# Narrower condition layers, the mixing load on ScalarE's queue, tile 1's values behind tile 0's scores, and half of tile 0's queries in float32r passes

## The chip, the cores and the metric

The kernel runs on 8 cores of one Trainium2 chip, four on each of two dies. Each core works on its own 8 of 64 batches, and no core talks to another. A core has TensorE (matrix products, PE in the profile; its weight loads are PEld), VectorE (DVE), ScalarE (ACT), GpSimd (POOL) and SyncE (SP), which here only issues transfers. ScalarE can issue transfers too. The engines run side by side and wait for one another at semaphores; each takes its own instructions in the order written. The metric is the device time of the slowest core in microseconds (us).

## The reference

Per batch there are 32 tokens (channels) of 512 features. Of one block of a network, this is what matters here:

```
att   = softmax(gelu(gelu(cond @ W0 + b0) @ W1 + b1) @ W2 + b2)    # 8 weights for each batch
h     = einsum('bk,koi->boi', att, weight) mixed over channels of x, + att @ bias_k
q     = (h @ Wq).reshape(B, S, 32, 16);  latent = h @ Wc           # 512 -> 64
k, v  = latent @ Wk, latent @ Wv;        rope on q and k
out   = softmax(q k^T / 4) v @ Wo;       x1 = x + out
x2    = x1 + ffn(grouped_conv(x1, 9 taps) + ctx + bias)            # ffn: W, gates, four small adapters
```

## The kernel before

A core's 8 batches are two tiles of four batches, 128 token rows each; t is 0 or 1 in every function. The program is written by hand, engine by engine: one list of calls for each, no scheduler. PSUM is eight banks of 128 x 512 floats, four for each tile, and they are used again from stage to stage.

First stage. `condition_mlp` computes the two gelu layers and the logits on TensorE. The columns of the condition are repeated 16 times (`PAD = P // B`), so each layer's product has 128 columns though only 8 are read. `keep_clock` issues products of a constant whose result nobody reads. ScalarE does gelu and exp, VectorE blends the eight kernels by the weights: `blend` multiplies 34 rows of 8 (32 kernel rows, one of ones that gives the sum, one that picks the token's own weight), `blend_sum` adds up, then reciprocal and `mix_blocks` give the block matrix `mix_blk`, per tile. GpSimd makes `bias_blk`. `channel_mix` on TensorE gives the hidden rows `hid`.

Second stage. `latent`, `keys` and `values` go over the latent vector. `queries` multiplies `hid` by `wq_sb`: for tile 0 in plain float32 in two halves of the depth (q = 0, 1 and q = 2, 3), for tile 1 in three float32r passes. A float32r operand holds the leading part of a number, so tile 1 is `hid_hi` by `wq_hi` (`queries_high`), `hid_hi` by `wq_lo` (`queries_rest`) and `hid_lo` by `wq_hi` (`queries_low`). ScalarE makes the high parts by a copy (`weight_high`, chunk by chunk, `hidden_high`), GpSimd the low parts by a subtraction (`weight_low`, L963; `hid_lo`, L986). In the profile `hid_hi` and `hid_lo` carry the names of the buffers they lie in, conv_hi and conv_lo. `rope_parts` and `rope` on VectorE turn k and q and need the cosines in `tables_sb`; `turn` and `turn_sum` transpose them on TensorE; `key_blocks` and `query_copy` on ScalarE bring them to SBUF. `scores` of a tile needs all its four key blocks and its query copy; then come softmax, `attend`, the output projection, convolution and feed-forward.

Loads. SyncE issues first, mixing, x_in, latent, wq (first half, `wq_in[0]`), tables, wq (second half, `wq_in[1]`), wo, late, wf, wlora in this order; ScalarE issues the condition's.

Of the kernel before, what the change touches and what calls it, by code (L numbers as in the profile page):

```python
# [9 lines left out]
B = BATCH // CORES  # L10
# [26 lines left out]
BLENDED = {"kernels": C, "sum": 1, "own_weight": 1}  # L37
MIXING = {"mix": (C + 2) * KMIX, "bias_rows": C, "own_batch": NB, "cw_t": C, "side": C, "quarter": HH}
# [18 lines left out]
def build(nc, first, condition, mixing, x_tok, latent_w, wq, tables, wo, late, wf, wlora, out):  # L57
# [10 lines left out]
    with ctx:  # L68
# [45 lines left out]
        mix_max, mix_inv = sb("mix_max", [P, T]), sb("mix_inv", [P, T])  # L114
        blended_cols, blended = columns(BLENDED)
        mix_prod, mix_all, mix_blk = sb("mix_prod", [P, T, blended, KMIX]), sb("mix_all", [P, T, blended]), sb("mix_blk", [P, T, NB, C])
        bias_own, bias_blk = sb("bias_own", [P, NB, C]), sb("bias_blk", [P, T, NB, C])
        mix_bias = sb("mix_bias", [P, T, P])
# [22 lines left out]
        hid_hi, hid_lo = conv_hi[:, 0, :, :], conv_lo[:, 0, :, :]  # L141
        g_max, g_sum, g_inv = sb("g_max", [P, T]), sb("g_sum", [P, T]), sb("g_inv", [P, T])
# [32 lines left out]
        def in_batches(a, t): return a[:, t, :, :].rearrange("m q (b o) -> m b q o", o=C)  # L175
        def half_columns(n): return slice(F // 2 * n, F // 2 * (n + 1))
# [4 lines left out]
        PAD = P // B  # L181
        def repeated(a, n): return a.unsqueeze(1).to_broadcast([a.shape[0], n, a.shape[1]])
        ps_mid1, ps_mid2 = bank(T - 1, A)[:, 0:P], bank(T - 1, BB)[:, 0:P]
# [19 lines left out]
        mix_prod_ready, mix_all_ready, mix_ready = sem("mix_prod_ready"), sem("mix_all_ready"), sem("mix_ready")  # L203
        bias_own_ready, bias_blk_ready = sem("bias_own_ready"), sem("bias_blk_ready")
# [60 lines left out]
        def _(pe):  # L265
# [5 lines left out]
            def condition_mlp():  # L271
# [8 lines left out]
                keep_clock(bank(0, A), 1, F // 2)  # L280
# [44 lines left out]
            def queries(n):  # L325
                pe.wait_ge(wq_in[n], 16)
                for q in range(NP // 2 * n, NP // 2 * (n + 1)):
                    mm = pe.matmul(ps_q(0), hid[:, 0, q, :], wq_sb[:, q, :], start=(q == 0), stop=(q == NP - 1))  # L328
                if n == 1:
                    mm.then_inc(q_mm, 1)  # L330

            def queries_high():
                pe.wait_ge(hid_hi_ready, 1)
                pe.wait_ge(val_ready, 2)
                for q in range(NP):
                    pe.wait_ge(wq_hi_ready, q + 1)
                    pe.matmul(ps_q(1), hid_hi[:, q, :], wq_hi[:, q, :], start=(q == 0), stop=False)

            def queries_rest():
                for q in range(NP):  # L340
                    pe.wait_ge(wq_lo_ready, q + 1)
                    pe.matmul(ps_q(1), hid_hi[:, q, :], wq_lo[:, q, :], start=False, stop=False)  # L342

            def queries_low():
                pe.wait_ge(hid_lo_ready, 1)
# [180 lines left out]
            queries(0)  # L526
# [3 lines left out]
            queries(1)  # L530
# [50 lines left out]
        def _(dve):  # L581
# [9 lines left out]
            weights_of = mixing_part("mix").rearrange("p (o k) -> p o k", k=KMIX)  # L591

            def blend(t):

                dve.wait_ge(weight_ready, t + 1)
                dve.tensor_tensor(mix_prod[:, t, :, :], weight[:, t, :].unsqueeze(1).to_broadcast([P, blended, KMIX]),
                                  weights_of, ALU.mult).then_inc(mix_prod_ready, 1)
# [5 lines left out]
            def mix_reciprocal(t):  # L603
                dve.wait_ge(mix_all_ready, t + 1)
                dve.reciprocal(mix_inv[:, t:t + 1], mix_all[:, t, blended_cols["sum"]]).then_inc(mix_inv_ready, 1)

            def mix_blocks(t):

                dve.wait_ge(mix_inv_ready, t + 1)
                dve.scalar_tensor_tensor(mix_blk[:, t, :, :],  # L610
                                         mix_all[:, t, blended_cols["kernels"]].unsqueeze(1).to_broadcast([P, NB, C]),
                                         mix_inv[:, t:t + 1],
                                         mixing_part("own_batch").unsqueeze(2).to_broadcast([P, NB, C]),
                                         ALU.mult, ALU.mult).then_inc(mix_ready, 1)
# [128 lines left out]
            for t in range(T):  # L743
                blend(t)
                blend_sum(t)
                mix_reciprocal(t)
                mix_blocks(t)
# [49 lines left out]
        def _(act):  # L797
# [20 lines left out]

            def hidden_high():
# [57 lines left out]
            act.dma_start(condition_sb[:, :], condition).then_inc(condition_in, 16)  # L877
            act.wait_ge(ones_set, 1)
# [7 lines left out]
            for t in range(T):  # L886
                act.wait_ge(mix_max_ready, t + 1)
                act.activation(weight[:, t, :], ps_logit(t), ACT.Exp, bias=mix_max[:, t:t + 1]).then_inc(weight_ready, 1)
# [13 lines left out]
            act.activation(wk_hi[:, :], wk_sb, ACT.Copy).then_inc(wk_hi_ready, 1)  # L902
# [191 lines left out]
```

## Time and profile before

| | |
|---|---|
| median of 3 runs | 59.08 us (59.08 to 59.18) |
| the profiled execution's own time | 58.96 us |
| its span on the slowest cores (0 and 6) | 57.1 us |
| spans of all cores | 56.9 to 57.1 us |
| TensorE busy, share of the span | 50.7 us, 89% |
| VectorE, ScalarE, GpSimd busy | 31.7, 29.4, 25.1 us |
| transferred | 6.53 MB |

The span goes from a core's first instruction to its last; the device time is 1.86 us longer than the longest span. All times inside the execution are counted from the start of the core's span. TensorE's share is an average: it is nearly always busy from 34 us on and has gaps ahead of that.

### The profile page before, as it was taken

The page shows a single profiled execution, that of the slowest core. Times are in us where ns is not written, and L with a number is a line of the kernel's source. Part 1 is how long each engine was busy: PE and PEld are TensorE (multiplying, and loading weights), DVE is VectorE, ACT ScalarE, POOL GpSimd, SP SyncE. Part 2 cuts the span into 40 slices and gives each one's busy share as a digit, 9 for nine tenths or more (in the row PEclk, how much of TensorE's full clock was granted, in tenths as well). Part 3 has the DMA queues.
Part 4 walks back from the last instruction along what each step waited for, and adds up shares of the span by engine and source line. Part 5 has one row for each costly group of instructions (what it writes and reads, how often), then busy time and mean ns, then how long its engine had stood idle before and what let it go on. Part 6 is the DMA issues. An engine that isn't in the chain of part 4 may idle for free.

```text
span 57.1 us, 1533 instructions; the slowest of 8 cores (56.9 to 57.1 us)
## 1 busy us (share of the span) xinstructions
PE 50.7 (89%) x640; PEld 38.8 (68%) x640; DVE 31.7 (55%) x71; ACT 29.4 (51%) x64; POOL 25.1 (44%) x25
## 2 busy tenths in 40 slices
PE   4999858999989999974989799999999999999910
PEld 1366617988346676663866566786798999999900
DVE  2000389785599590299699531858286332447530
ACT  1812910354979996995975890095502404243100
POOL 6900706999299991069980009019960000000000
PEclk9999999999999999999999999999999999999998
DMA  0784999899999996153000000000000000000252
GB/s 0 165 86 176 327 241 207 183 309 414 417 378 329 304 237 103 58 124 92 6 0 11 0 0 0 0 6 11 6 0 0 0 11 0 0 0 0 98 177 93
DMA packets 3431, 6.53 MB, mean 114 GB/s; under 512 B 382, under 2 KB 2430, under 8 KB 3168
## 3 DMA queue, kind: packets, MB, share of 16 engines
q1 hardware_dynamic: 2992, 6.10, 37.0%
q10 hardware_dynamic: 432, 0.33, 1.8%
q8 instruction: 5, 0.08, 0.7%
q14 instruction: 2, 0.02, 0.1%
HBM read 5.35 MB, written 0.52 MB: 103 GB/s over the span
## 4 chain that ended last, share of the span: by engine, by line
PE 53%; DMA 21%; DVE 11%; SPq 4%; ACT 3%; issue 3%
DMA tables_sb<-in_tables 21%; PE ps L473 10%; PE ps L450 4%; PE ps L439 4%; PE ps L445 4%; PE ps L489 4%; PE ps L483 4%; PE ps L494 4%; PE ps L328 3%; PE ps L387 3%; DVE prob L664 2%; DVE s_max L660 2%; PE ps L400 2%; PE ps L347 2%; PE ps L342 2%
## 5 line engine op out<-in xcount | busy, mean ns | idle before, releaser
L963 POOL TENSOR_TENSOR wf_lo<-wf_raw,wf_hi 128x548 fp32r<-128x548 f32 x4 | 5.4, 1356 | 7.2 <-ACT wf_hi L893 7.2
L967 POOL TENSOR_TENSOR wo_lo<-wo_raw,wo_hi 128x512 fp32r<-128x512 f32 x4 | 5.0, 1284 | 3.2 <-ACT wo_hi L897 3.2
L473 PE MATMUL ps<-late_sb,x_ph 128*128 128x128 f32 x48 | 5.8, 277 | 0.0
L473 PEld LDWEIGHTS ps<-late_sb,x_ph 128*128 128x128 f32 x48 | 5.6, 192 | 0.3 <-issue 0.2
L963 POOL TENSOR_TENSOR wq_lo<-wq_sb,wq_hi 128x512 fp32r<-128x512 f32 x4 | 5.0, 1278 | 1.2 <-ACT wq_hi L893 1.2
L269 PE MATMUL ps<-const-bfloat16-1.0 128*128 128x512 bf16 (+1 forms) x12 | 4.5, 503 | 0.8 <-PEq L1086 0.8
L827 ACT ACTIVATE k_blk<-ps,mixing_sb 128x512 f32<-128x512 f32 x8 | 4.9, 699 | 0.0
L328 PE MATMUL ps<-wq_sb,hid 128*128 128x512 f32 x8 | 3.8, 592 | 0.0
L982 POOL MEMSET val_blk<- 128x4352 f32 x1 | 3.7, 3721 | 0.0
L303 PE MATMUL ps<-mix_blk,x_in 128*128 128x128 f32 x16 | 2.5, 287 | 0.8 <-DVE mix_blk L610 0.8
L642 DVE TENSOR_TENSOR q_rot<-ps,tables_sb 128x512 f32<-128x512 f32 x2 | 1.4, 692 | 3.0 <-PE ps L347 2.4
L303 PEld LDWEIGHTS ps<-mix_blk,x_in 128*128 128x128 f32 x16 | 2.1, 191 | 1.3 <-DVE mix_blk L610 1.3
L660 DVE TENSOR_REDUCE s_max<-ps 128x16 f32<-128x512 f32 x4 | 2.7, 683 | 0.4 <-PE ps L400 0.4
L702 DVE TENSOR_TENSOR conv_lo<-ps,conv_hi 128x512 fp32r<-128x512 f32 x2 | 1.4, 691 | 2.9 <-ACT conv_hi L856 2.9
L400 PE MATMUL ps<-k_blk,q_t 64*32 64x128 f32 x128 | 2.3, 273 | 0.7 <-issue 0.7
L269 PEld LDWEIGHTS ps<-const-bfloat16-1.0 128*128 128x128 bf16 x12 | 1.4, 124 | 2.2 <-issue 1.9
L489 PE MATMUL ps<-wf_lo,conv_hi 128*128 128x292 f32 (+1 forms) x16 | 2.9, 302 | 0.0
L664 DVE TENSOR_TENSOR prob<-ps,s_max 128x512 f32<-128x512 f32 x4 | 2.8, 691 | 0.1
L411 PE MATMUL ps<-tables_sb,prob 128*128 128x128 f32 x16 | 2.4, 283 | 0.5 <-ACT prob L837 0.5
L837 ACT ACTIVATE prob<-prob 128x512 f32<-128x512 f32 x4 | 2.5, 626 | 0.6 <-DVE prob L664 0.6
L856 ACT ACTIVATE conv_hi<-ps 128x512 fp32r<-128x512 f32 x2 | 1.2, 598 | 3.1 <-PE ps L473 3.1
L483 PE MATMUL ps<-wf_hi,conv_hi 128*128 128x292 f32 (+1 forms) x16 | 2.8, 295 | 0.0
(122 smaller groups left out, 119.8 us busy)
## 6 DMA issues: line engine op xcount, KB each, us to landing
wf_raw<-in_wf SPq DMA_DIRECT2D x1, 1096.0 KB, 17.3
wq_sb<-in_wq SPq DMA_DIRECT2D x2, 512.0 KB, 11.5
wo_raw<-in_wo SPq DMA_DIRECT2D x1, 1024.0 KB, 13.7
val_blk<-val SPq DMA_DIRECT2D x8, 68.0 KB, 3.9
x_in<-in_x_tok SPq DMA_DIRECT2D x1, 512.0 KB, 6.7
latent_sb<-in_latent_w SPq DMA_DIRECT2D x1, 512.0 KB, 8.2
tables_sb<-in_tables SPq DMA_DIRECT2D x1, 336.0 KB, 11.9
out<-q_rot SPq DMA_DIRECT2D x2, 128.0 KB, 1.8
```

The source lines that it names most:

```text
L269: pe.matmul(acc[:, 0:width], busy[:, 0:P], busy[:, 0:width], start=True, stop=True)
L303: mm = pe.matmul(ps_hid(t)[:, q * P:(q + 1) * P], x_in[:, t, q * M:(q + 1) * M], mix_blk[:, t, :, :].rearrange("r b o -> r (b o)"), start= ...
L328: mm = pe.matmul(ps_q(0), hid[:, 0, q, :], wq_sb[:, q, :], start=(q == 0), stop=(q == NP - 1))
L473: mm = pe.matmul(ps_y(t)[:, b * P:(b + 1) * P], x1_ph[:, t, b, d:d + M], wconv[:, d, :], start=False, stop=(d == 2), skip_group_check=True)
L483: pe.matmul(ps_outer(t, n), conv_hi[:, t, q, :], wf_hi[:, q, outer_columns(n)], start=(q == 0), stop=False)
L489: pe.matmul(ps_outer(t, n), conv_hi[:, t, q, :], wf_lo[:, q, outer_columns(n)], start=False, stop=False)
L660: dve.tensor_reduce(s_max[:, t, own(half)], score_rows(t, half), AX.X, ALU.max).then_inc(s_max_ready, 1)
L664: dve.tensor_tensor(prob[:, t, own(half), :], score_rows(t, half), s_max[:, t, own(half)].unsqueeze(2).to_broadcast([P, SLOTS, C]), ALU.su ...
L827: act.activation(k_blk[:, t, e, :, :].rearrange("p c n -> p (c n)"), ps_tk(t), ACT.Copy, scale=mixing_part("quarter")[:, e:e + 1]).then_in ...
L963: pool.tensor_tensor(lo[:, n, :], raw[:, n, :], hi[:, n, :].bitcast(f32), ALU.subtract).then_inc(lo_ready, 1)
L967: pool.tensor_tensor(wo_lo[:, c, :], wo_raw[:, c, :], wo_hi[:, c, :].bitcast(f32), ALU.subtract)\
L982: pool.memset(val_blk[:, :, :, :, :], 0.0).then_inc(blocks_cleared, 1)
```

## The change

The two gelu layers' products have 32 columns in place of 128, and one `keep_clock` product between them is dropped. The mixing load is issued by ScalarE behind the condition's, and is no longer SyncE's second. The blend covers the 32 kernel rows only: the sum comes out of ScalarE's exp, the own weight from a product on GpSimd and a reduction on VectorE, and one reciprocal serves both tiles. Of tile 0's queries the second half (q = 2, 3) is done in float32r passes, so the parts of `wq` are made in the order 2, 3, 0, 1, and ScalarE waits for `wq_in[1]` ahead of all four. Tile 1's values move behind tile 0's scores. The diff, cut to its core:

```diff
-        PAD = P // B
+        PAD = C // B
+        SPLIT_FIRST, SPLIT_LAST = (2, 3), (0, 1)
+        hid_part_hi, hid_part_lo = conv_hi[:, 1, 0:NP // 2, :], conv_lo[:, 1, 0:NP // 2, :]
 # SyncE
-            sp.dma_start(mixing_sb[:, :], mixing).then_inc(mixing_in, 16)
 # TensorE
                 second_bias(0)
-                keep_clock(bank(0, A), 1, F // 2)
...
-            def queries(n):
-                pe.wait_ge(wq_in[n], 16)
-                for q in range(NP // 2 * n, NP // 2 * (n + 1)):
-                    mm = pe.matmul(ps_q(0), hid[:, 0, q, :], wq_sb[:, q, :], ...)
+            def queries_plain():          # q = 0, 1 as before
+            def queries_parts():
+                pe.wait_ge(hid_hi_ready, 1)
+                pe.wait_ge(hid_lo_ready, 1)
+                for n, q in enumerate(SPLIT_FIRST):
+                    pe.wait_ge(wq_hi_ready, n + 1)
+                    pe.matmul(ps_q(0), hid_part_hi[:, n, :], wq_hi[:, q, :], start=False, stop=False)
+                    pe.matmul(ps_q(0), hid_part_lo[:, n, :], wq_hi[:, q, :], start=False, stop=False)
+                for n, q in enumerate(SPLIT_FIRST):
+                    pe.wait_ge(wq_lo_ready, n + 1)
+                    mm = pe.matmul(ps_q(0), hid_part_hi[:, n, :], wq_lo[:, q, :], ...)
             queries_high()
             queries_rest()
-            values(1)
             turn(0, q_roped, q_rot, ps_tq(0), q_turned)
             queries_low()
             scores(0)
+            values(1)
             turn_sum(1, q_parts, q_rot, q_sin, ps_tq(1), q_turned)
 # ScalarE
             act.dma_start(condition_sb[:, :], condition).then_inc(condition_in, 16)
+            act.dma_start(mixing_sb[:, :], mixing).then_inc(mixing_in, 16)
...
             act.activation(wk_hi[:, :], wk_sb, ACT.Copy).then_inc(wk_hi_ready, 1)
+            hidden_part_high()
...
+            act.wait_ge(wq_in[1], 16)
+            weight_high(wq_sb, wq_hi, wq_hi_ready, SPLIT_FIRST)
             act.wait_ge(wq_in[0], 16)
-            weight_high(wq_sb, wq_hi, wq_hi_ready, range(0, 2))
-            act.wait_ge(wq_in[1], 16)
-            weight_high(wq_sb, wq_hi, wq_hi_ready, range(2, NP))
+            weight_high(wq_sb, wq_hi, wq_hi_ready, SPLIT_LAST)
             value_copy(0)
             key_blocks(0, range(HH))
             key_blocks(1, range(0, 3))
-            value_copy(1)
+            wo_high(0)
             query_copy(0)
             key_blocks(1, range(3, HH))
-            wo_high(0)
             wo_high(1)
             wo_high(2)
+            value_copy(1)
             query_copy(1)
 # VectorE
-            for t in range(T):
-                blend(t); blend_sum(t); mix_reciprocal(t); mix_blocks(t)
+            blend(0); mix_reciprocal(); blend_sum(0); own_inverse(); own_weight(); mix_blocks(0)
+            blend(1); blend_sum(1); mix_blocks(1)
 # GpSimd
+            pick_own()
             bias_blocks(0)
             bias_blocks(1)
             pool.memset(val_blk[:, :, :, :, :], 0.0).then_inc(blocks_cleared, 1)
-            for n in range(NP):
-                weight_low(wq_sb, wq_hi, wq_lo, wq_hi_ready, wq_lo_ready, n)
             pool.wait_ge(hid_hi_ready, 1)
+            pool.tensor_tensor(hid_part_lo, hid[:, 0, NP // 2:NP, :], hid_part_hi.bitcast(f32), ALU.subtract)...
+            for n, q in enumerate(SPLIT_FIRST + SPLIT_LAST):
+                pool.wait_ge(wq_hi_ready, n + 1)
+                pool.tensor_tensor(wq_lo[:, q, :], wq_sb[:, q, :], wq_hi[:, q, :].bitcast(f32), ALU.subtract)...
+            pool.wait_ge(hid_hi_ready, 2)
             pool.tensor_tensor(hid_lo, hid[:, 1, :, :], hid_hi.bitcast(f32), ALU.subtract).then_inc(hid_lo_ready, 1)
```

How TensorE's program reads from the turned keys of tile 0 to the scores of tile 0. Before (a row is one or several products, output first, then its operands, then the size of what is streamed and the count):

```order
L387 MATMUL ps<-tables_sb,k_rot 128x128 x4
L328 MATMUL ps<-wq_sb,hid 128x512 x2
L387 MATMUL ps<-tables_sb,k_rot 128x128 x4
L337 MATMUL ps<-wq_hi,conv_hi 128x512 x4
L342 MATMUL ps<-wq_lo,conv_hi 128x512 x4
L369 MATMUL ps<-tables_sb,lat 32x128 x16
L387 MATMUL ps<-tables_sb,q_rot 128x128 x4
L347 MATMUL ps<-wq_hi,conv_lo 128x512 x4
L400 MATMUL ps<-k_blk,q_t 32x128 x32
```

The same stretch now, up to the moved values:

```order
L398 MATMUL ps<-tables_sb,k_rot 128x128 x4
L336 MATMUL ps<-wq_hi,conv_hi 128x512
L337 MATMUL ps<-wq_hi,conv_lo 128x512
L336 MATMUL ps<-wq_hi,conv_hi 128x512
L337 MATMUL ps<-wq_hi,conv_lo 128x512
L340 MATMUL ps<-wq_lo,conv_hi 128x512 x2
L398 MATMUL ps<-tables_sb,k_rot 128x128 x4
L348 MATMUL ps<-wq_hi,conv_hi 128x512 x4
L353 MATMUL ps<-wq_lo,conv_hi 128x512 x4
L398 MATMUL ps<-tables_sb,q_rot 128x128 x4
L358 MATMUL ps<-wq_hi,conv_lo 128x512 x4
L411 MATMUL ps<-k_blk,q_t 32x128 x32
```

Two plain products (L328) have become six in float32r that read `wq_hi` and `wq_lo`, and the 16 values products (L369) stand no longer between the passes.

ScalarE's program from its first weight part on. Before:

```order
L893 ACTIVATE wq_hi<-wq_sb 128x512 x4
L816 ACTIVATE val<-ps 128x16x16 x2
L827 ACTIVATE k_blk<-ps,mixing_sb 128x512 x7
L816 ACTIVATE val<-ps 128x16x16 x2
L832 ACTIVATE q_t<-ps 128x512
L827 ACTIVATE k_blk<-ps,mixing_sb 128x512
L897 ACTIVATE wo_hi<-wo_raw 128x512 x3
L832 ACTIVATE q_t<-ps 128x512
```

And now:

```order
L921 ACTIVATE wq_hi<-wq_sb 128x512 x4
L838 ACTIVATE val<-ps 128x16x16 x2
L853 ACTIVATE k_blk<-ps,mixing_sb 128x512 x7
L925 ACTIVATE wo_hi<-wo_raw 128x512
L858 ACTIVATE q_t<-ps 128x512
L853 ACTIVATE k_blk<-ps,mixing_sb 128x512
L925 ACTIVATE wo_hi<-wo_raw 128x512 x2
L838 ACTIVATE val<-ps 128x16x16 x2
L858 ACTIVATE q_t<-ps 128x512
```

The first row keeps its place, but its first instruction now waits for the second half of wq; tile 1's value copies have gone from ahead of tile 0's query copy to ahead of tile 1's.

GpSimd's program now, between the bias blocks and the parts of wo:

```order
L985 TENSOR_TENSOR pick_prod<-weight,mixing_sb 128x16
L993 TENSOR_SCALAR bias_blk<-bias_own,picked,mix_inv 128x128 x2
L1018 MEMSET val_blk 128x4352
L1020 TENSOR_TENSOR conv_lo<-hid,conv_hi 128x256
L1023 TENSOR_TENSOR wq_lo<-wq_sb,wq_hi 128x512 x4
L1025 TENSOR_TENSOR conv_lo<-hid,conv_hi 128x512
```

The rows L985 and L1020 are new; the four subtractions of wq and the one of tile 1's hidden rows stand behind one another as before.

## Rows read from the trace of the kernel before

**Rows 1.** Span and mean granted clock of core 0.
```profile
core 0: 57.1 us, clock 0.997
```

**Rows 2.** Chain that ended last, core 0: start us, us, what.
```profile
3.07 11.89 DMA tables_sb<-in_tables
...
14.98 0.69 DVE k_rot L642
...
17.77 1.72 PE ps L328 x4
...
21.79 0.60 PE ps L369 x32
...
22.97 0.94 PE ps L347 x4
...
23.94 0.69 DVE q_rot L642
...
25.28 0.33 PE ps L378
...
27.11 1.18 PE ps L400 x63
...
33.70 1.21 PE ps L439 x4
```

**Rows 3.** Timeline of ScalarE, core 0: start, us, instruction, idle before.
```profile
14.65 1.16 ACT L893 ACTIVATE wq_hi<-wq_sb 128x512 fp32r<-128x512 f32 x2
16.23 1.15 ACT L893 ACTIVATE wq_hi<-wq_sb 128x512 fp32r<-128x512 f32 x2 [0.42 <-DMA wq_sb<-in_wq]
17.28 0.64 ACT L816 ACTIVATE val<-ps 128x256 f32<-128x256 f32 x2
17.81 4.16 ACT L827 ACTIVATE k_blk<-ps,mixing_sb 128x512 f32<-128x512 f32 x7
...
24.09 1.69 ACT L897 ACTIVATE wo_hi<-wo_raw 128x512 fp32r<-128x512 f32 x3
```

**Rows 4.** Timeline of GpSimd, core 0.
```profile
10.42 3.72 POOL L982 MEMSET val_blk<- 128x4352 f32 x1
15.38 5.00 POOL L963 TENSOR_TENSOR wq_lo<-wq_sb,wq_hi 128x512 fp32r<-128x512 f32 x4 [1.23 <-ACT wq_hi L893]
20.32 1.30 POOL L986 TENSOR_TENSOR conv_lo<-hid,conv_hi 128x512 fp32r<-128x512 f32 x1
```

**Rows 5.** Timeline of TensorE, core 0: the first stage, and one later pass.
```profile
0.78 2.72 PE L269 MATMUL ps<-const-bfloat16-1.0 128*128 128x512 bf16 x6 [0.78 <-PEq L1086]
3.29 0.63 PE L277 MATMUL ps<-first_sb 128*128 128x128 f32 x2
...
6.95 1.03 PE L269 MATMUL ps<-const-bfloat16-1.0 128*128 128x512 bf16 x4
...
19.69 1.17 PE L337 MATMUL ps<-wq_hi,conv_hi 128*128 128x512 f32 x4
```

**Rows 6.** Timeline of VectorE, core 0: the latent's last subtraction.
```profile
13.95 0.29 DVE L634 TENSOR_TENSOR lat_parts<-ps,lat_parts 64x128 fp32r<-64x128 f32 x1 [0.63 <-ACT lat_parts L804]
```

**Rows 7.** SyncE's issues, core 0.
```profile
1.18 0.42 SPq L240 DMA_DIRECT2D mixing_sb<-in_mixing  x1
1.64 0.43 SPq L241 DMA_DIRECT2D x_in<-in_x_tok  x1
```

**Rows 8.** The page's 40 slices of 1.43 us, tenths: the 16 DMA engines' busy share.
```profile
DMA  0784999899999996153000000000000000000252
```

**Rows 9.** Second load of wq, issue to landing (max): core 1, then core 6.
```profile
L245 SPq DMA_DIRECT2D wq_sb<-in_wq x1: 782/782/782, 3.7 to 3.7; - x1
...
DMA to landing us min/median/max: 8.5/9.6/10.8
...
L245 SPq DMA_DIRECT2D wq_sb<-in_wq x1: 742/742/742, 3.8 to 3.8; - x1
...
DMA to landing us min/median/max: 10.3/11.0/11.7
```

More of the change, by code:

```diff
@@ L36 @@
 CONDITION = {"w1": COND, "b1": 1, "w2": KMIX}
-BLENDED = {"kernels": C, "sum": 1, "own_weight": 1}
-MIXING = {"mix": (C + 2) * KMIX, "bias_rows": C, "own_batch": NB, "cw_t": C, "side": C, "quarter": HH}
+MIXING = {"mix": C * KMIX, "bias_rows": C, "pick": KMIX, "own_batch": NB, "cw_t": C, "side": C, "quarter": HH}
 LATENT = {"wc": NP * P, "wk": F}
@@ L525, in _ @@
             keys(0)
-            queries(0)
+            queries_plain()
             keys(1)
@@ L529, in _ @@
             turn(0, k_roped, k_rot, ps_tk(0), k_turned)
-            queries(1)
+            queries_parts()
             turn(1, k_roped, k_rot, ps_tk(1), k_turned)
@@ L601, in blend_sum, with own_inverse, mix_blocks, own_weight @@
                 dve.tensor_reduce(mix_all[:, t, :], mix_prod[:, t, :, :], AX.X, ALU.add).then_inc(mix_all_ready, 1)
-            def mix_reciprocal(t):
-                dve.wait_ge(mix_all_ready, t + 1)
[L605 to L614, printed above, removed]
+            def own_inverse():
+                dve.wait_ge(mix_inv_ready, 1)
+                dve.tensor_tensor(own_inv[:, :, :], mixing_part("own_batch").unsqueeze(1).to_broadcast([P, T, NB]),
+                                  mix_inv[:, :].unsqueeze(2).to_broadcast([P, T, NB]), ALU.mult).then_inc(own_inv_ready, 1)
+            def mix_blocks(t):
+                dve.wait_ge(own_inv_ready, 1)
+                dve.wait_ge(mix_all_ready, t + 1)
+                dve.tensor_tensor(mix_blk[:, t, :, :], mix_all[:, t, :].unsqueeze(1).to_broadcast([P, NB, C]),
+                                  own_inv[:, t, :].unsqueeze(2).to_broadcast([P, NB, C]), ALU.mult).then_inc(mix_ready, 1)
+            def own_weight():
+                dve.wait_ge(pick_prod_ready, 1)
+                dve.tensor_reduce(picked[:, :], pick_prod[:, :, :], AX.X, ALU.add).then_inc(picked_ready, 1)
             def context_bias():
@@ L742, in _ @@
             dve.wait_ge(mixing_in, 16)
-            for t in range(T):
[L744 to L747, printed above, removed]
+            blend(0)
+            mix_reciprocal()
+            blend_sum(0)
+            own_inverse()
+            own_weight()
+            mix_blocks(0)
+            blend(1)
+            blend_sum(1)
+            mix_blocks(1)
             hidden(0)
@@ L887, in _ @@
                 act.wait_ge(mix_max_ready, t + 1)
-                act.activation(weight[:, t, :], ps_logit(t), ACT.Exp, bias=mix_max[:, t:t + 1]).then_inc(weight_ready, 1)
+                act.activation(weight[:, t, :], ps_logit(t), ACT.Exp, bias=mix_max[:, t:t + 1],
+                               accum_out=mix_sum[:, t:t + 1]).then_inc(weight_ready, 1)
             act.wait_ge(mixing_in, 16)
@@ L1034, in constants @@
         "quarter": (row[:, None] // D % HH == np.arange(HH)[None, :]).astype(f),
+        "pick": (row[:, None] % C // SHARE == np.arange(KMIX)[None, :]).astype(f),
         "own_batch": (row[:, None] // C == np.arange(NB)[None, :]).astype(f),
@@ L1044 @@
     kernels = np.tile(a["L0_cond_weight"][..., 0].transpose(2, 1, 0).reshape(C, C * KMIX), (NB, 1))
-    ones, rows = np.ones((P, KMIX), np.float32), np.arange(P)
-    own_weight = (rows[:, None] % C // SHARE == np.arange(KMIX)[None, :]).astype(np.float32)
     biases = np.tile(np.repeat(a["L0_cond_bias_k"], SHARE, axis=0), (NB, 1))
```

62 lines of the change are left out of this document (39 added, 23 removed).

## The prediction, made before the changed kernel ran

> **What bounds the kernel now.** I read four views, in this order: the spans, the chain that ended last, the timelines of ScalarE and GpSimd in the middle of the program, and the landings of the loads.
>
> The execution's own time is 58.96 us and core 0's span 57.1 [rows 1], so 1.86 lie outside the span. The median of the runs shown is 59.08, 0.12 above that execution, so what is added to 58.96 may well be measured 0.1 higher.
>
> In the chain [rows 2] look at what stands ahead of the first long run of products. On core 0 it is no computation but the load of the tables: VectorE had its last latent part done at 13.95 + 0.29 = 14.24 [rows 6] and began the keys' rope at 14.98, when the tables had landed, so 0.74 us of slack lie ahead of that point. From there the chain runs through TensorE to tile 1's last query pass (22.97), the rope of q (23.94), the transposes (25.28) and tile 1's scores (27.11), then softmax; from 33.70 on TensorE is the chain nearly to the end. A shift of the 23.94 therefore goes on to the end one for one: nothing between it and 33.70 waits for anything else that comes later by itself.
>
> ScalarE's timeline [rows 3] shows a second load that is nearly late. It makes two of wq's high parts at 14.65, then stands 0.42 us for the second half of wq, and makes the other two at 16.23. GpSimd [rows 4] is busy with the low parts from 15.38, four without a gap, then tile 1's low hidden rows from 20.32 to 21.62. Today that wait costs nothing: GpSimd still has the parts of chunks 0 and 1 to do.
>
> **The change, part by part.**
>
> *The first stage.* The pair of pieces of a 128-column layer took 0.63 us with its latency [rows 5]. Ninety-six of 128 columns fewer save at least nothing, if the weight load sets the pace, and at most three quarters, 0.47. I take 0.2 for each of the two layers, as the second layer can't start before its bias product is through anyway. VectorE loses a reciprocal ahead of each tile's blocks and two of 34 rows; the nearest row, its shortest here, is 0.29 [rows 6], so between 0 and 0.3 a tile. The added own-weight product is 16 elements wide on GpSimd, which has nothing else at that time, and GpSimd's bias blocks and memset [rows 4] start earlier with it. Together some 0.5 us, and all of it runs into the tables: the 0.74 of slack grows to 1.2. What hides it is the load, and it would be worth 0.5 only if the tables landed earlier by as much. The extra copy of half of tile 0's hidden rows on ScalarE falls in the same slack, and its subtraction on GpSimd lies between the memset, which ended at 14.14 [rows 4], and the first part of wq.
>
> *The order of the issues.* Without the mixing load, x_in's issue moves from 1.64 to 1.18 [rows 7] and everything behind it on SyncE by 0.46. The mixing load goes out at about the same time from ScalarE, whose table load comes 0.4 later and is still done before the first gelu. Does the second half of wq land 0.46 earlier? The same bytes stand ahead of it, and the engines are at nine tenths or more from the fourth slice on [rows 8]; a load behind a full queue lands when the bytes ahead of it are through. But the first slices show sevens, eights and fours, so part of the head start may be kept. Bounds: 0 and 0.46. I take 0.15, nearer to the nines.
>
> The Trainium skill bears on this. Its page DMA: Bandwidth & Descriptors, section Issuing engines are not separate DMA queues, says that transfers issued from different engines run on the same 16 DMA engines and interleave, and that spreading the issues saves only the issuing engine's time. By that the second queue brings no bandwidth and the gain ends at 0.46 us, where rows 8 alone would leave more open; the sum would then be 59.1 at the least, and the first rival below would need some other cause.
>
> *Tile 0's second half of queries.* Two plain products take 1.72 us [rows 2]; six float32r products take, at 0.94 for four [rows 2], 1.41. That is 0.3 less of TensorE. It isn't earned: the last of them needs the second low part from GpSimd, and the rope of keys and of tile 0's q are not what the end waits for once the next point holds.
>
> *All four parts behind the second half of wq.* This is the edit that decides. ScalarE now waits for it ahead of the first part, so the chain of parts starts at 16.23 on core 0 and not at 14.65. From there, by core 0's rows:
> - GpSimd's first low part starts 15.38 - 14.65 = 0.73 behind ScalarE's first part: 16.96;
> - four of them until the hidden rows' subtraction take 20.32 - 15.38 = 4.94: 21.90;
> - that subtraction takes 1.30 [rows 4]: 23.20;
> - the last pass (the one at 22.97 today) can only start then. From standing, such a pass of four took 1.17 to its end [rows 5], with 0.06 for two semaphores: VectorE starts tile 1's rope at 24.43.
>
> Today that is 23.94 [rows 2]: 0.49 later. The values products that used to stand ahead of the pass (0.60) have left TensorE's path, but TensorE then only stands waiting for GpSimd, so that 0.60 is not a gain.
>
> ScalarE has the same start. Its four parts end at 16.23 + 2.10, the value copies take 17.81 - 17.28 = 0.53, seven key blocks 4.06 (4.16 less the overlap of 0.1), one wo part 1.69 / 3 = 0.56, and a query copy about as long as a key block, 0.59 [rows 3]: 24.1. So tile 0's scores could start at 24.1, just ahead of the pass's end. The wo part put in front of the query copy is hidden by 0.2 to 0.3 us; without the cover it would cost 0.56.
>
> *Values behind scores.* Behind the last pass TensorE does tile 0's scores (about 1.0 of the 1.18 that the later one takes to its end) and then the values (0.60), some 1.55 together, while VectorE's path to the transposes is 25.28 - 23.94 = 1.34 [rows 2]. As the scores start 0.1 ahead of VectorE, the transposes wait about 0.1 for the values; bounds 0 and 0.4. ScalarE's two value copies (0.64) fit into the transposes.
>
> **Sum.** 58.96 + 0.49 + 0.10 - 0.15 = 59.40. The first stage counts 0.
>
> **The rivals.**
>
> *The second half of wq lands early enough (faster).* The landings differ by core: 3.7 + 10.8 = 14.5 on core 1, 3.8 + 11.7 = 15.5 on core 6 [rows 9], against 16.2 on core 0. The new chain takes 8.20 from landing to VectorE's rope, so it breaks even with 23.94 at 15.74, or 15.64 with the 0.10 of the values. If the new issue order brings every core to 15.5, the rope starts at 23.70 and the time is 58.96 - 0.24 + 0.10 = 58.8; at core 1's landing the rope would start at 22.70 and the time be 57.8, if nothing else held it. For it: the ragged first slices, and a core that already does it. Against it: the metric takes the slowest of eight cores, and the bytes are the same.
>
> *The whole head start is kept, and the two cancel (no change).* Landing at 15.77, rope at 23.97, values 0.10: 58.96 + 0.03 + 0.10 = 59.1.
>
> *The mixing load in a second queue holds up x_in and what is behind it.* If the two queues share the engines and the second half of wq lands 0.5 later, 59.0 + 0.5 + 0.6 makes 60.0.
>
> *The clock.* Six constant products took 2.72 us at the start, 0.45 each, and four later ones 1.03 [rows 5]: TensorE went from its 1.2 GHz level to 2.4 in between. With less work there it could rise later. What then runs at half speed is the logits, the context and the constant products, which end at 7.98, up to 1 us more (the four constant ones alone 1.03 again); less the 0.5 gained it stays within the 0.74 of slack. This doesn't move the sum.
>
> **How the numbers follow.** Forecast (parts late by the landing, 59.2 to 59.7): 0.54. Earlier landing, faster: 0.25. Cancelled: 0.16. Later still: 0.05. About 0.2% (0.12 us) is what a measurement of this kernel can tell from no change: faster 0.25, same 0.17, slower 0.58. The range of 8 in 10 takes in the cancelled case, the better part of the faster one and the bounds of the values and the landing: 58.6 to 59.9. The forecast's own is 59.2 to 59.8.
>
> **What would show it.** In the profile after: ScalarE idle up to the landing ahead of the first wq part, and that landing at about 16.0 on the slowest cores; GpSimd's subtraction of tile 1's hidden rows ending about 7.0 after it; the last query pass starting right behind; VectorE waiting for the tables longer than 0.74; the values products between the scores and the transposes; cores ordered by their landing, spread by more than the 0.2 of today. Wrong if the load lands before 15.6 everywhere, or if the subtractions no longer stand ahead of the last pass.

## The result, and the profile after

| | before | after |
|---|---|---|
| median | 59.08 us (58.97 to 59.18, 4 runs) | 62.58 us (62.34 to 62.98, 4 runs) |
| ratio | | 1.0587 [1.0498, 1.0677] |
| profiled execution | 58.96 us | 62.98 us |
| its slowest span | 57.1 us, core 0 | 61.2 us, core 3 |

Some executions are slower because the cores of one die are granted a lower clock; every ratio here leaves such executions out, while the medians are of all.

The kernel became 5.9% slower: 3.50 us, where 0.3 to 0.4 were forecast, and outside the range. The page of the profile says at once where to look. This is part 4, the chain that ended last, on core 3, the shares by engine and the first of those by line:

```profile
PE 70%; DMA 13%; DVE 5%; ACT 3%; issue 2%; POOL 1%; ACTq 1%; POOLq 0%
DMA mixing_sb<-in_mixing 13%; PE ps L484 9%; PE ps L304 5%; PE ps L411 4%; PE ps L461 4%; PE ps L450 3%; PE ps L456 3%; PE ps L494 3%; PE ps L500 3%; PE ps L505 3%; PE ps L323 3%; PE ps L329 3%; PE ps L271 3%; PE ps L398 3%; DVE prob L682 2%; DVE s_max L678 2%
```

The largest entry is a load, and not the tables of [rows 2] or the second half of wq of [rows 9]: it is the mixing load, the one whose move I had priced at nothing. The same chain in order of time (start us, us, what):

```profile
1.18 8.08 DMA mixing_sb<-in_mixing
9.39 0.79 POOL ctx_prod L1011
10.23 1.22 PE ps L296 x2
11.45 1.71 PE ps L271 x4
13.16 0.85 PE ps L304 x4
...
16.60 2.01 PE ps L323 x16
...
26.76 1.15 PE ps L358 x4
```

The load is issued at 1.18 and lands at 9.26. Behind it stand a product on GpSimd (the context product), its two products on TensorE, the four constant products, and only then the channel mixing (L304). The DMA issues say the same; these rows are from core 3 (KB, median us from issue to landing), of before first:

```profile
x_in<-in_x_tok SPq DMA_DIRECT2D x1, 512.0 KB, 5.6
...
mixing_sb<-in_mixing SPq DMA_DIRECT2D x1, 188.0 KB, 2.4
```

and of after:

```profile
x_in<-in_x_tok SPq DMA_DIRECT2D x1, 512.0 KB, 7.3
...
mixing_sb<-in_mixing ACTq DMA_DIRECT2D x1, 184.0 KB, 8.1
```

Over the eight cores the mixing load landed at 3.6 to 5.5 us before and at 7.1 to 9.3 after, 8.2 on the mean, each time 0.2 to 0.8 behind x_in, whose own landing moved little (7.3 to 8.4 before, 6.9 to 8.7 after).

TensorE's timeline on core 3 shows what the late load costs beyond its own lateness. It answers to [rows 5]:

```profile
6.05 1.22 PE L289 MATMUL ps<-condition_sb,mid_rows 128*128 128x128 f32 x4
10.23 1.22 PE L296 MATMUL ps<-ctx_prod,ones 128*128 128x256 f32 x2 [2.95 <-POOL ctx_prod L1011]
11.24 1.91 PE L271 MATMUL ps<-const-bfloat16-1.0 128*128 128x512 bf16 x4
12.95 1.06 PE L304 MATMUL ps<-mix_blk,x_in 128*128 128x128 f32 x4
...
18.47 0.47 PE L366 MATMUL ps<-wk_hi,lat_parts 128*128 128x512 f32 x1
```

and this is the same stretch of before, core 0:

```profile
5.95 0.71 PE L288 MATMUL ps<-condition_sb,mid_rows 128*128 128x128 f32 x4 [0.17 <-DVE mid_rows L584]
6.50 0.62 PE L295 MATMUL ps<-ctx_prod,ones 128*128 128x256 f32 x2
...
8.81 0.71 PE L303 MATMUL ps<-mix_blk,x_in 128*128 128x128 f32 x4 [0.82 <-DVE mix_blk L610]
...
13.47 0.47 PE L355 MATMUL ps<-wk_hi,lat_parts 128*128 128x512 f32 x1
```

In these two stretches, the channel mixing starts at 12.95 instead of 8.81 (+4.1), the first product of the keys at 18.47 instead of 13.47 (+5.0), the last query pass at 26.76 instead of 22.97 (+3.8). The span is 4.1 longer. TensorE stood idle for 2.95 us, and when it went on its products took the long times of its 1.2 GHz level: 1.22 for the two context products instead of 0.62, 1.91 for the four constant ones instead of 1.03. Core 3 itself has no record of a change of its clock, and so its mean is printed as 1.000; the level is read from the durations, and the four logits products at 6.05 took 1.22 instead of 0.71 already ahead of the wait. Core 4 has the clock's own record. Its windows from 6 to 16 us (time of PE, PEld, DVE, ACT, POOL with their counts, then the granted clock, the DMA share and GB/s):

```profile
6.00:8.00 2.00, 0.12 (x2) 0.00 (x0) 0.55 (x3) 0.93 (x5) 0.17 (x1) 0.82 1.00 272
8.00:10.00 2.00, 1.33 (x3) 0.81 (x4) 1.45 (x8) 0.00 (x0) 1.63 (x4) 0.50 0.88 143
10.00:12.00 2.00, 2.00 (x7) 1.25 (x6) 0.67 (x2) 0.00 (x0) 2.00 (x3) 0.50 0.96 216
12.00:14.00 2.00, 2.00 (x12) 2.00 (x11) 0.16 (x1) 0.28 (x1) 2.00 (x1) 0.50 1.04 405
14.00:16.00 2.00, 2.00 (x18) 1.85 (x17) 1.67 (x4) 1.10 (x3) 0.45 (x2) 0.98 1.00 404
```

Its clock fell from 2.4 to 1.2 GHz at 7.3 us, in a stretch in which TensorE was busy for 0.12 of 2 us, and rose again at 14.1, after the first stage was nearly through. By the records it fell in the wait on three cores (4, 6, 7) and rose again at 11.4 to 14.8; on four (0, 1, 2, 5) it rose for the first time at 12.7 to 15.6. In the kernel before it rose at 5.0 to 6.6 on the seven cores that have a record.

The wait that I had made decisive isn't there. ScalarE makes wq's high parts without any wait for the load, and GpSimd's chain follows (answers to [rows 3, 4]; core 3):

```profile
19.65 2.20 ACT L921 ACTIVATE wq_hi<-wq_sb 128x512 fp32r<-128x512 f32 x4
```

```profile
20.37 5.04 POOL L1023 TENSOR_TENSOR wq_lo<-wq_sb,wq_hi 128x512 fp32r<-128x512 f32 x4 [1.79 <-ACT wq_hi L921]
```

The second half of wq had landed at 15.07 on this core, 4.6 us earlier. A delay further ahead had swallowed the wait, but not the chain of parts behind it: on all eight cores VectorE starts tile 1's rope 8.27 to 8.30 us behind the start of ScalarE's first part, and the span ends 41.5 to 41.6 behind that start (42.2 to 42.5 before). What moved is this start, from 14.5 to 15.0 us before to 16.8 to 19.7.

### The profile page after: what moved, and what is told of

Same layout as the page of the kernel before. It is cut to its first block, busy times and chain, and to the rows that moved or that the text cites. A ratio compares the mean times of both kernels' runs of the same rounds, so it can differ in the third digit from the quotient of the medians.

```text
span 61.2 us, 1545 instructions; the slowest of 8 cores (58.3 to 61.2 us)
## 1 busy us (share of the span) xinstructions
PE 53.2 (87%) x641; PEld 41.4 (68%) x641; DVE 31.5 (51%) x72; ACT 30.0 (49%) x67; POOL 26.4 (43%) x27
## 4 chain that ended last, share of the span: by engine, by line
PE 70%; DMA 13%; DVE 5%; ACT 3%; issue 2%; POOL 1%; ACTq 1%; POOLq 0%
DMA mixing_sb<-in_mixing 13%; PE ps L484 9%; PE ps L304 5%; PE ps L411 4%; PE ps L461 4%; PE ps L450 3%; PE ps L456 3%; PE ps L494 3%; PE ps L500 3%; PE ps L505 3%; PE ps L323 3%; PE ps L329 3%; PE ps L271 3%; PE ps L398 3%; DVE prob L682 2%; DVE s_max L678 2%
## 5 line engine op out<-in xcount | busy, mean ns | idle before, releaser
L271 PE MATMUL ps<-const-bfloat16-1.0 128*128 128x512 bf16 (+1 forms) x11 | 5.1, 610 | 0.8 <-PEq L1124 0.8
L822 ACT ACTIVATE mix_bias<-ps 128x128 f32<-128x128 f32 x2 | 0.6, 278 | 8.0 <-PE ps L314 8.0
L296 PE MATMUL ps<-ctx_prod,ones 128*128 128x256 f32 x2 | 1.2, 713 | 3.0 <-POOL ctx_prod L1011 3.0
L304 PEld LDWEIGHTS ps<-mix_blk,x_in 128*128 128x128 f32 x16 | 3.3, 291 | 0.4 <-DVE mix_blk L627 0.3
L1011 POOL TENSOR_TENSOR ctx_prod<-first_sb,mixing_sb 128x256 f32<-128x256 f32 x1 | 0.8, 783 | 6.5 <-DMA mixing_sb<-in_mixing 6.5
L304 PE MATMUL ps<-mix_blk,x_in 128*128 128x128 f32 x16 | 3.4, 368 | 0.0
L642 DVE TENSOR_TENSOR hid<-ps,mix_bias 128x512 f32<-128x512 f32 x2 | 1.4, 691 | 3.3 <-PE ps L304 3.3
## 6 DMA issues: line engine op xcount, KB each, us to landing
wf_raw<-in_wf SPq DMA_DIRECT2D x1, 1096.0 KB, 16.4
```

Source lines behind the costliest of these rows:

```text
L271: pe.matmul(acc[:, 0:width], busy[:, 0:P], busy[:, 0:width], start=True, stop=True)
L304: mm = pe.matmul(ps_hid(t)[:, q * P:(q + 1) * P], x_in[:, t, q * M:(q + 1) * M], mix_blk[:, t, :, :].rearrange("r b o -> r (b o)"), start= ...
```

## The experiments

**The mixing load back on SyncE's queue.** Everything else as in the changed kernel:

```diff
             sp.dma_start(first_sb[:, :], first).then_inc(first_in, 16)
+            sp.dma_start(mixing_sb[:, :], mixing).then_inc(mixing_in, 16)
...
-            act.dma_start(mixing_sb[:, :], mixing).then_inc(mixing_in, 16)
```

> The changed kernel with the mixing load issued by SyncE again, second, as before. Theory 1 (the whole loss comes from the mixing load landing at 7.1 to 9.3 us instead of 3.6 to 5.5, and from what is queued behind it): the load lands by 5.5 us, the time falls from 62.6 to 59 to 59.5. Theory 2 (the prediction's chain: all four parts of wq behind the landing of its second half) is only now to be seen, since in the changed kernel the landing at 14.5 to 15.9 came before ScalarE was ready at 16.5 to 19.7: the first part starts at 16.0 to 16.2 on the slowest cores and the time is about 59.5, 0.4 above the kernel before. If the second stage has a fault of its own beside that, the time stays above 60.

Measured: 59.49 us against 59.27, ratio 1.0039 [0.9992, 1.0085]. The mixing load landed at 3.7 to 5.7 us again. So 3.1 of the 3.5 us (62.58 - 59.49) are the load, 3.3 if each kernel is set against the one before that ran beside it. The rest of the change stands near the 59.4 that the prediction gave for the whole, though by the interval its 0.2 us aren't told from no change. The chain on core 2 (span 58.2), the slowest core of the slowest execution, 59.96 us, is the one that the prediction described:

```profile
4.02 12.59 DMA wq_sb<-in_wq
16.60 0.02 issue
16.62 0.64 ACT wq_hi L921
17.26 0.07 issue
17.33 5.03 POOL wq_lo L1023 x4
22.36 1.24 POOL conv_lo L1025
23.60 0.04 issue
23.65 1.19 PE ps L359 x4
24.84 1.09 PE ps L412 x64
```

From the landing at 16.60 to the end of the last pass at 24.84 are 8.24 us, and VectorE starts tile 1's rope at 24.88, 8.28 behind the landing; the prediction had worked out 8.20 for the latter from [rows 3 to 5]. On seven of the eight cores it is 8.27 to 8.30. The starts of ScalarE's first part and of the rope stand in the timelines of core 2:

```profile
16.62 2.19 ACT L921 ACTIVATE wq_hi<-wq_sb 128x512 fp32r<-128x512 f32 x4 [1.94 <-DMA wq_sb<-in_wq]
```

```profile
24.88 0.69 DVE L661 TENSOR_TENSOR q_rot<-ps,tables_sb 128x512 f32<-128x512 f32 x1 [2.40 <-PE ps L359]
```

The longest spans go with the latest landings: 16.6 on core 2 with 58.2, 16.0 on core 1 with 57.5, 15.1 on cores 3 and 7 with 56.8 and 56.6. On core 0 the load landed at 13.75, and ScalarE came to its first part only at 15.27: there the first stage set the start, not the landing. From the start of that part to the span's end are 41.5 to 41.7 us on all eight cores.

**That edit alone, in the kernel before.** The opposite edit, made to the kernel before:

```diff
-            sp.dma_start(mixing_sb[:, :], mixing).then_inc(mixing_in, 16)
...
             act.dma_start(condition_sb[:, :], condition).then_inc(condition_in, 16)
+            act.dma_start(mixing_sb[:, :], mixing).then_inc(mixing_in, 16)
```

> The kernel before with this one edit: the mixing load goes out from ScalarE behind the condition's. Theory 1: it lands with x_in, at 7 to 9 us, and the time rises by most of what the whole change cost or more, 62.5 to 63.5, since the gain of the second stage is missing. Rival (the load is only late together with the narrow layers or the dropped constant product): 59.1 to 60.

Measured: 63.02 us, ratio 1.0548 [1.0386, 1.071]; the load landed at 7.4 to 8.4. One moved line makes a loss of this size without any other part of the change (the two intervals overlap). On its slowest core, core 1:

```profile
8.86 1.22 PE L294 MATMUL ps<-ctx_prod,ones 128*128 128x256 f32 x2 [2.25 <-POOL ctx_prod L976]
9.87 1.91 PE L268 MATMUL ps<-const-bfloat16-1.0 128*128 128x512 bf16 x4
11.58 1.06 PE L302 MATMUL ps<-mix_blk,x_in 128*128 128x128 f32 x4
```

**Why the load is late: the queues exchanged.** Is ScalarE's queue slow, or do two queues share the engines? Here the mixing load is SyncE's and x_in is ScalarE's:

```diff
-            sp.dma_start(x_in[:, :, :], x_tok).then_inc(x_loaded, 16)
+            sp.dma_start(mixing_sb[:, :], mixing).then_inc(mixing_in, 16)
...
-            act.dma_start(mixing_sb[:, :], mixing).then_inc(mixing_in, 16)
+            act.dma_start(x_in[:, :, :], x_tok).then_inc(x_loaded, 16)
```

> The changed kernel with the two loads exchanged: mixing from SyncE, second, x_in from ScalarE, behind the condition's. Both are in different queues again, as in the changed kernel, but now mixing is on SyncE's. Theory A (two queues share the 16 engines packet by packet, and mixing's packets of 1472 bytes get a small share of the bytes beside 4096-byte packets): mixing still lands late, at about 6 to 9 us, because x_in's packets on ScalarE's queue and those of latent behind it on its own compete; it then lands earlier than in the changed kernel only by what its place ahead of latent gives. Theory B (ScalarE's queue is served late in itself, whatever it carries): mixing lands by 5.5 us and x_in is the late one, after 8.5 us.

Measured: 61.66 us (2 runs); the mixing load, from SyncE's queue this time, landed at 6.8 to 8.0 and x_in at 7.0 to 8.7. It isn't the queue that issues it: the load is late when x_in is in the other one.

**x_in held back.** The changed kernel with SyncE waiting for the mixing load:

```diff
+            sp.wait_ge(mixing_in, 16)
             sp.dma_start(x_in[:, :, :], x_tok).then_inc(x_loaded, 16)
```

> The changed kernel with one wait more: SyncE issues x_in, and so every load behind it, only when the mixing load on ScalarE's queue has landed. Theory A (two queues share the 16 engines packet by packet, so x_in's 4096-byte packets hold up mixing's 1472-byte ones): with nothing in SyncE's queue beside it the mixing load lands between 3.6 and 5.7 us again, as from SyncE's queue. Theory B (ScalarE's queue is late by itself, or its second transfer is): it still lands at 6.5 to 9. Every other load is then 2 to 4 us later in any case, so the time says nothing and should be 61 to 64 us.

Measured: the mixing load landed at 3.6 to 5.1, 4.0 on the mean, from ScalarE's queue and behind the condition's; 62.27 us (one run). On core 3, GpSimd has its product at 3.88 instead of 9.39:

```profile
3.88 0.61 POOL L1012 TENSOR_TENSOR ctx_prod<-first_sb,mixing_sb 128x256 f32<-128x256 f32 x1 [0.98 <-DMA mixing_sb<-in_mixing]
```

That excludes a slow queue, and leaves what stands in SyncE's queue beside it, x_in first. The time is that of core 0, where the second half of wq landed at 18.45.

**x_in in smaller packets.** Mixing has 128 packets of 1472 bytes (184 KB in 128 rows), x_in 128 of 4096. If the engines take one from each queue in turn, 128 packets of x_in go through before the last of mixing, which is all of x_in. Cut in halves they would be 256 KB, cut in quarters 128 KB.

```diff
-            sp.dma_start(x_in[:, :, :], x_tok).then_inc(x_loaded, 16)
+            sp.dma_start(x_in[:, 0, :], x_tok[:, 0, :]).then_inc(x_loaded, 16)
+            sp.dma_start(x_in[:, 1, :], x_tok[:, 1, :]).then_inc(x_loaded, 16)
```

> The changed kernel with x_in loaded by two transfers, one for each tile (packets of 2048 bytes in place of 4096, the same bytes). It is the test of how the two queues share the engines. Theory A (turn by turn, packet by packet): the 128 packets of mixing pass beside 128 of x_in's, and those are now half of x_in's bytes, so mixing lands about a microsecond or more earlier than x_in, at 5.5 to 7 us against 7.1 to 9.3 in the changed kernel. Theory B (the queues share by bytes, or mixing waits for something else): mixing lands as late as before, within 0.5 us of the changed kernel's, beside x_in.

The second kernel cuts each of these in two again:

> The changed kernel with x_in in four transfers of 1024-byte packets, smaller than mixing's 1472. Theory A: whole packets took 7.1 to 9.3 us, mean 8.2, for mixing's landing and halves 6.2 to 8.3, mean 7.1; quarters should give 5.5 to 7.5, mean below 6.8. Were the bytes ahead of it what counts and not how they are cut, the mean would stay at 7 to 8. SyncE issues three more, so x_in and what is behind it lands up to 1.3 us later; the time should be 61 to 63 us.

Measured, the mixing load's landing as a mean over the cores, with its bounds:

| packets of x_in | mixing landed | time |
|---|---|---|
| 4096 bytes | 8.2 us (7.1 to 9.3) | 62.58 us |
| 2048 bytes | 7.1 us (6.2 to 8.3) | 61.84 us (1 run) |
| 1024 bytes | 6.1 us (5.7 to 6.6) | 60.71 us (3 runs; before 60.23 beside it, 1 run) |
| x_in held back | 4.0 us (3.6 to 5.1) | 62.27 us (1 run; the same before) |

The times of the last two rows don't compare with those above them: from 16.4 us on at the earliest, for 7 to 15 us, their cores (in the last row six of the eight) were granted 0.81 of the clock, and the kernel before took 60.23 beside them instead of 59.1 to 59.3. The landings came ahead of that. The halves landed behind what was expected of them (a mean of 7.1 against 5.5 to 7), the quarters within it.

The records of the transfers of the changed kernel, core 1, show the turns themselves. Here are the packets started in each half of a microsecond, mixing's and the 4096-byte ones of SyncE's queue, summed over the 16 engines:

```
from us   mixing 1472 B   SyncE's 4096 B
2.5        2              29
3.0       16              18
3.5       30              29
4.0       18              20
4.5        6               4
5.0       19              11
5.5       20              24
6.0        6              30
6.5        9              43
7.0        2              33
```

About one for one as long as most of mixing is under way, so in that time mixing gets 1472 of 5568 bytes. It is so on every core: from the first to the 96th of mixing's 128 packets, 97 to 108 of the large ones start. After that fewer of mixing's start; as the records don't tell the engines apart, why isn't shown. That the landing goes by the size of x_in's packets is shown; the amounts only roughly: the bytes let by fall by 256 KB and then by 128, some 0.9 and 0.4 us at the 308 GB/s of core 0's window from 6 to 8 us, and the landings fell by 1.1 and 1.0. A part of it may be that SyncE issues the pieces one after another; this stays open.

**The clock held up.** The changed kernel, with the constant products ahead of the wait and more of them:

```diff
             condition_mlp()
+            keep_clock(bank(0, A), 12)
             context()
-            keep_clock(bank(0, A), 4)
```

> The changed kernel with the four constant products moved ahead of the context product and made twelve; mixing still comes late. It prices the clock. In the changed kernel TensorE stands idle 2 to 3 us for the context product, and the products behind it run at the 1.2 GHz level until 11.4 to 15.6 us. Theory 1 (clock and queue are a part of the loss of their own): the context product and channel mixing run mostly at the 2.4 GHz level and start directly behind the landing, time 60 to 61.3. Rival (the late landing alone is the loss): 62.3 or more, since the eight added products cost 1.7 us or more on TensorE.

Measured: 60.52 us, ratio 1.021 [1.0138, 1.0281], with the load still landing at 7.0 to 9.1. On core 6, its slowest:

```profile
7.25 4.09 PE L271 MATMUL ps<-const-bfloat16-1.0 128*128 128x512 bf16 x12
11.19 0.59 PE L296 MATMUL ps<-ctx_prod,ones 128*128 128x256 f32 x2
11.62 0.61 PE L304 MATMUL ps<-mix_blk,x_in 128*128 128x128 f32 x4
```

The context products take 0.59 instead of 1.22 and from their start to that of the channel mixing are 0.43 us instead of 2.72. So 2.1 of the 3.5 us weren't the lateness of the load but the constant products queued behind it and TensorE at its 1.2 GHz level; the remaining 1.0 against the kernel with the load back on SyncE is the lateness itself, together with what twelve constant products overrun.

**The context product out of the way.** Tile 0's channel mixing first, the context product behind it:

```diff
             condition_mlp()
-            context()
             keep_clock(bank(0, A), 4)
             channel_mix(0, range(0, 2))
             mixing_bias(0)
             channel_mix(0, range(2, NP))
+            context()
```

> The changed kernel with the context product moved behind tile 0's channel mixing on TensorE; the mixing load stays on ScalarE and late. It prices what is queued behind the wait. In the changed kernel tile 0's channel mixing started 3.7 us behind the landing of mixing on the slowest core (9.25 to 12.95), of which 2.9 are the context product and four constant products. Theory 1: it now starts about 1.5 us behind the landing (blend, sum, blocks), 2 us are won back and the time is 60.3 to 61. Rival (VectorE's blend sets the start, the queue on TensorE costs nothing): 62.3 to 62.6.

Measured: 62.16 us, ratio 1.0525 [1.0418, 1.0633]: a miss, 0.4 us won and not 1.6 to 2.3, and by the intervals not even that is sure. The trace is of the fastest of its five executions, 61.36 us. TensorE, core 1, then core 3:

```profile
6.36 1.03 PE L271 MATMUL ps<-const-bfloat16-1.0 128*128 128x512 bf16 x4
10.41 1.22 PE L304 MATMUL ps<-mix_blk,x_in 128*128 128x128 f32 x4 [3.03 <-DVE mix_blk L627]
```

```profile
7.05 1.91 PE L271 MATMUL ps<-const-bfloat16-1.0 128*128 128x512 bf16 x4
10.67 0.71 PE L304 MATMUL ps<-mix_blk,x_in 128*128 128x128 f32 x4 [1.70 <-DVE mix_blk L627]
```

The queue was gone: on all eight cores channel mixing started 1.9 to 2.0 us behind the landing, where in the changed kernel it started 3.5 to 3.7 behind. On core 1 the constant products ran at the 2.4 GHz level, TensorE was idle for 3.03 us behind them, the clock fell at 10.35, and four pieces of channel mixing took 1.22 where they take 0.61 to 0.71 at 2.4 GHz. From the landing to the first product of the keys were 8.3 and 8.8 us on cores 1 and 0, where the clock fell, and 7.0 to 7.1 on the six others; in the changed kernel they were 8.1 to 9.6, and with the clock held 6.6 to 7.9. So a fallen clock takes back 1.3 to 1.8 us of what the shorter queue gives. Whether the clock fell on the slowest cores of the other four executions isn't shown, as they have no trace.

**Without the split of tile 0's queries.** The kernel with the load back on SyncE, and tile 0's queries plain in both halves with wq's parts in the order 0 to 3; the narrow layers, the one reciprocal and the moved values stay:

```diff
-        SPLIT_FIRST, SPLIT_LAST = (2, 3), (0, 1)
+        SPLIT_FIRST, SPLIT_LAST = (0, 1), (2, 3)
...
-            queries_parts()
+            queries(1)
...
-            hidden_part_high()
...
-            act.wait_ge(wq_in[1], 16)
+            act.wait_ge(wq_in[0], 16)
             weight_high(wq_sb, wq_hi, wq_hi_ready, SPLIT_FIRST)
-            act.wait_ge(wq_in[0], 16)
+            act.wait_ge(wq_in[1], 16)
             weight_high(wq_sb, wq_hi, wq_hi_ready, SPLIT_LAST)
```

> The changed kernel with mixing issued by SyncE again and tile 0's queries in plain float32 as before, so that ScalarE makes the parts of wq in the order 0 to 3 again and waits for the second half of wq only ahead of the third; narrow layers, shared reciprocal and values behind scores stay. Theory 2 (in the changed kernel with mixing on SyncE the chain from that landing sets the end): 0.5 to 0.9 below that kernel's 59.5, so 58.5 to 58.9. If the chain did not matter: 59.3 to 59.5. Beside values_behind_only it shows what the narrow layers and the new blend are worth: nothing if the load of the tables hides them, up to 0.5 otherwise.

Measured: 58.58 us, ratio 0.9897 [0.9845, 0.9949]. The split with its wait costs 59.49 - 58.58 = 0.9 us (0.8 by the two ratios), and with it and the moved load gone the rest of the change is faster than before. The cost is the wait: ScalarE's first part starts at 14.2 to 15.1 us here and at 15.1 to 16.6 with the split, and from there on the two take about the same (41.6 to 42.0 and 41.5 to 41.7).

**The moved values alone.** The kernel before, with only `values(1)` behind `scores(0)` and the matching order of ScalarE's copies:

```diff
             queries_rest()
-            values(1)
             turn(0, q_roped, q_rot, ps_tq(0), q_turned)
             queries_low()
             scores(0)
+            values(1)
```

> The kernel before with one edit: tile 1's values behind tile 0's scores, and ScalarE's value copies and first wo part moved with them. By core 0's rows of before: the last query pass starts 0.6 earlier, at 22.4 (GpSimd's hidden rows are there at 21.6), the rope of q at 23.33; scores and values then hold TensorE until about 24.85, where the transposes started at 25.28: 0.4 less, 58.6 to 58.8 beside 59.1. If the values only move from one side of the path to the other: no change.

Measured: 58.44 us, ratio 0.9886 [0.9833, 0.9939], by the ratio 0.7 us faster than before, where 0.4 was expected; no kernel of the study is faster. Its chain on core 0 answers to the lower half of [rows 2]:

```profile
22.17 0.93 PE ps L347 x4
23.10 1.09 PE ps L400 x64
24.19 0.44 PE ps L369 x32
24.62 0.26 PE ps L378
```

The last pass starts at 22.17 instead of 22.97 and the transposes at 24.62 instead of 25.28, 0.66 earlier. As 58.44 and 58.58 lie within each other's spread, the narrow layers and the new blend are worth nothing that these runs can tell.

## Why the prediction was wrong, step by step

*The step that failed* is the one on the order of the issues: "The mixing load goes out at about the same time from ScalarE". It did go out as early (1.18 both times); it landed 4.0 us later on the mean (8.2 against 4.2), and I had looked at the issue only. The sum had this at nothing; the load alone makes 3.1 to 3.3 of the 3.5 us. That its bytes would then take turns with x_in's was within reach: one rival said that the two queues might share the engines (its sum, written 60.0, is 60.1), but asked only whether x_in and what is behind it is held up. The small load beside the large one is the one that is. And nobody had been named who waits for mixing: in the chain [rows 2] it doesn't appear, as before it was on time.

The page DMA: Bandwidth & Descriptors of the Trainium skill, section Issuing engines are not separate DMA queues, was weighed for bandwidth alone. Its sentence that such transfers interleave is borne out: the second half of wq landed no earlier than the issues account for, and the interleaving cost 3.1 us. The section Queues, rings and completion order of that page of the Trainium skill says that each DMA engine goes round between the queue rows for which it has work, packet by packet, and that a packet is typically about 9 to 17 descriptors. The one-for-one counts and the landings at three packet sizes agree with the turns; the counts are summed over engines, so a single engine's turns aren't shown. The size differs: what the profile counts as a packet here is one row, 128 rows are 8 for each engine if they are spread evenly (an estimate), and the counts of both rise side by side from mixing's first packets on, which speaks for turns shorter than these 8.

*The second half of wq, the wait for it and the chain of parts* was right as a mechanism and in size, 8.28 us for 8.20. In the changed kernel the chain of parts held as well, but it began where the late first stage let ScalarE begin, at 19.65 on core 3, long behind the landing; the wait itself could be seen only once the load was back. With the load back, the kernel was 0.2 us slower than before where the sum had 0.44.

*The first stage* was counted as nothing, and nothing was gained, but not for the reason given. The tables held VectorE up on cores 0 and 2 only in the kernel before (0.73 and 0.78 us; 0.14 at the most on the others), so 0.74 of slack was core 0's and not the kernel's. And the 0.5 mostly didn't come: with the load back, the first product of the keys starts at 12.8 and 13.0 us on cores 4 and 5, where the context products took 0.60, but at 13.4 to 14.1 on the six others, where they took 1.06, against 13.3 to 13.8 before. The clock's first rise is recorded at 8.8 to 9.9 on six cores there, and at 5.0 to 6.6 before. So *the clock rival* was right that the clock could rise later (four constant products took 1.72 on core 2 and not 1.03), and on those six cores it took back what the narrow layers gave. Whether it rose later because of the narrow layers, no run separates. In the changed kernel the clock and the queue behind the wait together became more than half of the loss.

*The values* were sized at 0.10 of loss. With the load back, the transposes on core 2 started 1.41 us behind VectorE's rope, 0.07 more than the 1.34 without the values in between. That holds only as long as TensorE waits for GpSimd; in the kernel before it doesn't, and there the same edit gives 0.7.

*No change, or faster by early landings*: neither came. The second half of wq landed at 15.2 us on the mean, against 15.6 before. But over all traces the means are 15.2 to 15.4 with the new order of the issues (the changed kernel, `before_mix_on_scalar`, `x_on_scalar`, `clock_held`, `context_behind`) and 15.3 to 15.6 with the old one (the kernel before, `mix_on_sync`, `no_query_split`, `values_behind_only`). So about 0.1 of the head start was kept, near the 0.15 taken. Of the 0.46 only 0.2 was there at the issue: on the mean SyncE issued this load at 3.52 instead of 3.73, as issuing the tables took it up to 1.43 us, and at the most 0.84 before. [Rows 8] also had its nines from the fifth slice on, not the fourth. The range stopped short of all this: it held no case in which the first stage itself comes late.

## What to carry to other kernels

A load that is moved to a second queue is no longer ahead of anything: price its landing and not its issue, by the bytes that take turns with it, and ask for each load what waits first when it is late, even if no chain names it today. When a wait appears ahead of TensorE, add what is queued behind it and what the clock takes until it rises; here that was 2.1 of the 3.5 us. And a change of several edits may hide its one good part: the values' move alone was worth 0.7 us.

## What the runs showed of the hardware

- Two queues with work share the DMA engines about packet for packet (97 to 108 packets of 4096 bytes beside 96 of 1472, on each of eight cores). A load of 184 KB in 1472-byte packets beside one of 512 KB in 4096-byte packets landed at 8.2 us on the mean, behind it by 0.2 to 0.8, instead of at 3.7 to 5.7 ahead of it in the same queue.
- TensorE's granted clock fell from 2.4 to 1.2 GHz within an idle wait of 2.55 us (core 4 of the changed kernel) and stayed at 1.2 through the next 5 us of nearly continuous work. With constant products in the gap the kernel got 2.1 us back. The end of the wait:

```profile
8.67 1.22 PE L296 MATMUL ps<-ctx_prod,ones 128*128 128x256 f32 x2 [2.55 <-POOL ctx_prod L1011]
```

- The exp that also gives the sum shows a second instruction of its own, a read of the accumulator of 0.19 us, per tile (core 3):

```profile
7.09 0.27 ACT L915 ACTIVATE weight<-ps,mix_max 128x8 f32<-128x8 f32 x1
7.25 0.19 ACT L915 ACTIVATION_READ_ACCUMULATOR weight<-ps,mix_max 128x1 f32 x1
```
